# A mixture kernel on eight cores: a new order of steps, shorter warm-up pieces, and the second output half's residual added in PSUM

### What is the reference?

```python
x = x + xattn0(layernorm(x), ctx)      # 8 heads, windows of 256 queries x 16 keys, softmax
x = x + ffn0(layernorm(x))             # 8 token groups, h2 = (x @ W1.T + b1) @ W2.T + b2, no nonlinearity
x = x + xattn1(layernorm(x), ctx)      # 16 heads, sigmoid scores in place of softmax
x = x + soft_moe(layernorm(x))         # below
def soft_moe(x):
    xn, se = rms_norm(x), rms_norm(slot_embeds)      # slot_embeds: 8 experts x 128 slots
    logits = einsum('bsd,etd->bset', xn, se)
    dispatch = softmax(logits over s)
    slots = einsum('bsd,bset->betd', xn, dispatch)
    processed = gelu(slots @ w1) @ w2
    combine = softmax(logits over all slots)
    return einsum('bnd,bsn->bsd', processed, combine)
```

### What does the change do?

The list of steps is a new one; all but a few of its steps are those of the old list, in another order. WARM_UP, the matmuls in a piece, goes from 4 to 2, and there are nine pieces in place of eight. `sums_out` and `finish` become one step for each output half; the reciprocal is taken in two halves. Two new steps on VectorE, `res_scale` and `res_add`, multiply the residual of the second output half by the softmax denominators and add it to bank 7 between the two products mix.1.0 and mix.1.1, which then waits for it; `finish.1` is a single multiplication. In `rstd` GpSimd waits for its own previous result before it overwrites the tile that this was made from. In the new list TensorE runs mix.0.0, sums, mix.1.0, mix.0.1, mix.1.1; the first five loads are k0, ctx, w.0.0, q0, w.0.1 as before. Of the list, the diff below shows the first and last lines.

```diff
-WARM_UP = 4
+WARM_UP = 2
-ORDER = """fold.0.0 rstd.A.0 keys_out warm.0 warm.6 ld_k0 fold.0.1 warm.4 warm.2 rstd.A.1 ld_ctx warm.3 warm.5 keys ld_w.0.0 center
-stats.A.0 aggr.A.0 scores_max.0 values_out scores_out.0 heads_k_out warm.1 fold.0.2 fuse.0.0 ld_q0 softmax_sum.0 warm.7
-ld_w.0.1 softmax_rec.0 heads_k stats.A.1 fold.0.3 softmax_out.0 bias.0 heads_v_out aggr.A.1 rstd.B.0 ld_v0 fuse.0.1 softmax.0
-ld_xT.0 rstd.A.2 csplit.0 scores_max.1 values scores.0 fuse.0.2 scores_out.1 fuse.0.3 attend_out.0 stats.B.0 probsT_out.0
-heads_v softmax_sum.1 probsT.0 rstd.B.1 scores.1 ld_pack fold.1.0 attend.0 fuse.1.0 softmax_rec.1 l1_keys softmax.1 aggr.B.0
-softmax_out.1 l1_keys_out scores.2 ld_w.0.2 scores_max.2 l1_values_out rstd.A.3 rstd.C.0 rstd.B.2 scores_out.2 ld_x.0 probsT.1
-wqo_lo rstd.C.1 l1_values attend.1 normed.B.0 fuse.1.1 xT.B.0 fuse.1.2 scores.3 attend_out.1 stats.A.2 probsT_out.1 fold.1.1
...
-own ld_w.3.2 hidden.5.0 shift.6 hidden_out.4.1 hidden_out.5.0 hidden.5.1 hidden.6.0 hidden.6.1 hidden_out.5.1 ld_w.3.0 part.4
-hidden_out.6.0 shift.7 hidden.7.0 hidden.7.1 process.2.1 process.2.0 part.5 process.3.0 hidden_out.6.1 ld_w.3.3 process.3.1
-processedT.0 sums_out hidden_out.7.0 hidden_out.7.1 res processedT.1 mix.0.0 ld_w.3.1 e2.6 part.6 sums procT_out.0 mix.1.0
-ld_slot e2.7 procT_out.1 mix.0.1 mix.1.1 part.7 proc_out.0 fill.0 ld_slotT res_out proc_out.1 finish
+ORDER = """ld_k0 ld_ctx warm.0 warm.1 fold.0.0 warm.2 fold.0.1 warm.3 ld_w.0.0 warm.4 warm.5 warm.6 warm.7 keys ld_q0 keys_out center
+fuse.0.0 ld_w.0.1 stats.A.0 ld_x.0 warm.8 ld_w.0.2 ld_xT.0 ld_w.0.3 fuse.0.1 ld_v0 ld_x.1 heads_k aggr.A.0 fuse.0.2 rstd.A.0
+rstd.A.1 scores_max.0 scores_out.0 rstd.B.0 scores.0 values_out values rstd.A.2 ld_b2 ld_pack fuse.0.3 stats.A.1 ld_o0 ld_xT.1
+fold.0.2 heads_v probsT.0 scores.1 softmax_sum.0 aggr.A.1 softmax_rec.0 attend.0 ld_w.1.0 ld_kv1 l1_keys ld_w.1.1 bias.0
+heads_k_out fuse.1.0 fold.0.3 softmax.0 ld_w.1.3 softmax_out.0 heads_v_out ld_xT.2 probsT_out.0 scores_max.1 csplit.0
+attend_out.0 ld_w.1.2 scores_out.1 fuse.1.1 stats.B.0 rstd.A.3 fold.1.0 fold.1.1 aggr.B.0 l1_keys_out scores.2 xT.B.0
+softmax_sum.1 rstd.B.1 l1_values softmax.1 softmax_rec.1 normed.B.0 scores_max.2 stats.A.2 softmax_out.1 fold.1.3 rstd.C.0
...
+hidden.3.0 fill.1 shift.1 hidden.0.1 e2.1 hidden.1.1 shift.2 part.5 e2.2 shift.3 shift.5 e2.3 shift.4 own S_out.3 hidden.2.1
+shift.6 hidden_out.2.0 hidden.3.1 hidden.4.0 hidden_out.3.0 hidden_out.0.1 process.0.0 process.1.0 process.0.1 process.1.1
+shift.7 hidden_out.1.1 hidden_out.2.1 hidden_out.3.1 e2.4 e2.5 hidden.4.1 hidden.5.0 hidden.5.1 hidden_out.4.0 ld_w.3.3
+hidden_out.4.1 hidden.6.0 hidden.6.1 hidden_out.5.0 hidden_out.5.1 hidden_out.6.0 hidden.7.0 hidden.7.1 process.2.1
+hidden_out.6.1 process.2.0 hidden_out.7.0 process.3.0 process.3.1 hidden_out.7.1 processedT.0 res e2.6 processedT.1
+procT_out.0 e2.7 mix.0.0 procT_out.1 proc_out.0 sums res_scale sums_out.0 part.6 mix.1.0 res_add mix.0.1 sums_out.1 mix.1.1
+ld_w.3.1 fill.0 res_out part.7 proc_out.1 ld_slotT finish.0 finish.1
...
                 if ch != "D":
                     pool.wait_ge(st_ready[ch], 2 * g + 2)
+                    if g >= 1:
+                        pool.wait_ge(rs_ready[ch], g)
                     g_.tensor_scalar(sc["ve" + ch], sc["mv" + ch][:, 1:4:2], LN_EPS, None, ALU.add).then_inc(ve_ready[ch], 1)
                 pool.wait_ge(ve_ready[ch], g + 1)
                 rs = sc["rsA"][:, 2 * g:2 * g + 2] if ch == "A" else sc["rs" + ch]
...
                 dve.wait_ge(spread_psum, 1)
                 v_.tensor_tensor(l_s(m), l_s(m), psum[:, 6 * 512:8 * 512], ALU.add).then_inc(own_shift, 1)
-            def sums():
+            def sums(q):
                 dve.wait_ge(sum_psum, 1)
-                v_.reciprocal(rec[:, :], bank[3]).then_inc(rec_done, 1)
-
-            def finish():
-                dve.wait_ge(rec_done, 1)
+                part = slice(q * GT, (q + 1) * GT)
+                v_.reciprocal(rec[:, part], bank[3][:, part]).then_inc(rec_done, 1)
+
+            def res_scale():
                 dve.wait_ge(res_done, 1)
-                for q in range(2):
-                    part = slice(q * GT, (q + 1) * GT)
-                    dve.wait_ge(y_psum, q + 1)
-                    v_.tensor_tensor(y[:, part], bank[6 + q][:, part], rec[:, part], ALU.mult).then_inc(y_mul, 1)
-                    dve.wait_ge(y_mul, q + 1)
-                    v_.tensor_tensor(y[:, part], y[:, part], resT[:, part], ALU.add).then_inc(y_ready, 1)
+                dve.wait_ge(sum_psum, 1)
+                v_.tensor_tensor(resT[:, GT:2 * GT], resT[:, GT:2 * GT], bank[3][:, GT:2 * GT], ALU.mult).then_inc(res_scaled, 1)
+
+            def res_add():
+                dve.wait_ge(res_scaled, 1)
+                dve.wait_ge(y_half, 1)
+                v_.tensor_tensor(bank[7][:, GT:2 * GT], bank[7][:, GT:2 * GT], resT[:, GT:2 * GT], ALU.add).then_inc(res_added, 1)
+
+            def finish(q):
+                dve.wait_ge(rec_done, q + 1)
+                dve.wait_ge(res_done, 1)
+                part = slice(q * GT, (q + 1) * GT)
+                dve.wait_ge(y_psum, q + 1)
+                if q == 1:
+                    v_.tensor_tensor(y[:, part], bank[6 + q][:, part], rec[:, part], ALU.mult).then_inc(y_ready, 1)
+                    return
+                v_.tensor_tensor(y[:, part], bank[6 + q][:, part], rec[:, part], ALU.mult).then_inc(y_mul, 1)
+                dve.wait_ge(y_mul, 1)
+                v_.tensor_tensor(y[:, part], y[:, part], resT[:, part], ALU.add).then_inc(y_ready, 1)
-                     "S_out": slots, "w1": w1_, "scale": scale, "top": top_of, "topT_out": topT, "shift": shift, "sums_out": sums, "finish": finish}
+                     "S_out": slots, "w1": w1_, "scale": scale, "top": top_of, "topT_out": topT, "shift": shift, "sums_out": sums, "res_scale": res_scale, "res_add": res_add, "finish": finish}
             for name, *which in STEPS:
                 if name in steps:
                     steps[name](*which)
...
             def mix(q, half):
                 pe_.wait_ge(proc_done, half + 1)
+                if (q, half) == (1, 1):
+                    pe_.wait_ge(res_added, 1)
                 pe_.wait_ge(own_shift, SM)
                 pe_.wait_ge(e2_done, (half + 1) * (SM // 2))
                 for m in range(half * (SM // 2), (half + 1) * (SM // 2)):
...
                                   l_s(m)[:, at:at + GT], start=m == 0, stop=m == SM - 1, skip_group_check=True)
                 if half == 1:
                     last.then_inc(y_psum, 1)
+                elif q == 1:
+                    last.then_inc(y_half, 1)
```

More of the change, by code:

```diff
@@ L57 @@
-heads_v softmax_sum.1 probsT.0 rstd.B.1 scores.1 ld_pack fold.1.0 attend.0 fuse.1.0 softmax_rec.1 l1_keys softmax.1 aggr.B.0
-softmax_out.1 l1_keys_out scores.2 ld_w.0.2 scores_max.2 l1_values_out rstd.A.3 rstd.C.0 rstd.B.2 scores_out.2 ld_x.0 probsT.1
-wqo_lo rstd.C.1 l1_values attend.1 normed.B.0 fuse.1.1 xT.B.0 fuse.1.2 scores.3 attend_out.1 stats.A.2 probsT_out.1 fold.1.1
-ld_w.0.3 fold.1.3 fuse.1.3 aggr.A.2 probsT.2 fold.1.2 ffn.0 xT.B.1 xT_out.B.0 attend.2 ld_b2 stats.B.1 softmax_sum.2 ld_o0
@@ new lines @@
+fold.1.2 aggr.A.2 scores_out.2 fold.2.2 l1_values_out xT_out.B.0 fuse.1.2 stats.A.3 bias.1 probsT_out.1 ld_x.2 softmax.2
+probsT.1 wqo_lo rstd.B.2 aggr.A.3 se_scale fold.2.0 rstd.C.1 scores_max.3 softmax_sum.2 fuse.1.3 softmax_rec.2 softmax_out.2
+csplit.1 ffn_out.0 scores_out.3 attend_out.1 scores.3 stats.C.0 aggr.C.0 probsT_out.2 fold.2.1 stats.B.1 softmax.3 aggr.B.1
+ffn.0 ld_w.2.2 attend.1 probsT.2 attend_out.2 normed.B.1 normed.C.0 fuse.2.0 ld_xT.3 wqo attend.2 fuse.2.1 fold.2.3 fuse.2.2
+softmax_sum.3 softmax_rec.3 xT.B.1 softmax_out.3 xT_out.B.1 stats.B.2 twin xT_out.C.0 ld_x.3 fold.3.0 rstd.B.3 squares.1
@@ new lines @@
+probsT_out.3 xT.C.0 aggr.B.2 fuse.2.3 probsT.3 ffn.1 bias.2 normed.B.2 csplit.2 squares.0 ffn_out.1 stats.C.1 query_out.0
+attend_out.3 xT_out.B.2 query.0 attend.3 stats.B.3 xT.B.2 fold.3.2 aggr.C.1 fold.3.3 fold.3.1 fuse.3.0 sig.0.0 ffn.2 fuse.3.1
+aggr.B.3 se_out.0 xT.C.1 sig.0.1 sig_out.0.1 rstd.C.2 sig_out.0.0 normed.C.1 ffn_out.2 xT_out.C.1 fuse.3.2 query.1 fuse.3.3
+normed.B.3 sig_out.0.2 stats.C.2 aggr.C.2 se_out.2 val.0.1 se_out.1 val.0.0 rstd.D.0 sig_out.0.3 query_out.1 sig.1.0 bias.3
@@ new lines @@
+xT.C.2 normed.C.2 csplit.3 val_out.0.1 proj_out.0 stats.D.0 xT_out.C.2 rstd.C.3 xT_out.B.3 sig_out.1.1 xT.B.3 proj.0 ffn_out.3
+aggr.D.0 ffn.3 ld_w.2.0 sig.1.1 query.2 sig_out.1.0 sig_out.1.3 stats.C.3 aggr.C.3 sig_out.1.2 query_out.2 normed.C.3
+val_out.1.1 rstd.D.1 sig_out.2.0 ld_w.2.1 proj_out.1 val.1.1 val.1.0 sig.2.0 xT.C.3 proj.1 sig.2.1 sig_out.2.1 stats.D.1
+xT_out.C.3 normed.D.0 se_out.3 sig_out.2.2 aggr.D.1 sig_out.2.3 query.3 val.2.0 query_out.3 val.2.1 val_out.2.1 normed_out.D.0
+xT.D.0 xT_out.D.0 normed.D.1 sig.3.0 sig_out.3.1 proj_out.2 sig_out.3.0 ld_qo stats.D.2 normed_out.D.1 proj.2 sig.3.1
@@ new lines @@
```

(14 more changed lines are left out.)

### What did one profiled run look like?

The page is one execution under the profiler, slowest core; times in us unless marked ns, Lnnn a source line. Parts: engine busy times, 40 slices in busy tenths (PEclk is TensorE's granted clock), DMA queues, the critical chain, the costliest instruction groups (busy, mean ns, idle before and its releaser), DMA issues.

```text
span 195.0 us, 3425 instructions; the slowest of 8 cores (194.3 to 195.0 us)
## 1 busy us (share of the span) xinstructions
PE 188.6 (97%) x1324; PEld 159.7 (82%) x1324; DVE 112.4 (58%) x233; ACT 112.6 (58%) x196; POOL 45.0 (23%) x54
## 2 busy tenths in 40 slices
PE   7999999999979999998999999999999999999995
PEld 7999979999868878767899789889999984785662
DVE  0050698897884487487556696795895940000063
ACT  0064344669758274658515979739847956746600
POOL 1000112141611170312610020000000790900900
PEclk9999999999999999999999999999999999999999
DMA  5999999999910000010050000000000000000001
GB/s 146 257 296 313 339 331 326 348 327 318 289 52 0 0 3 0 0 59 0 0 218 0 0 5 0 0 0 3 0 0 3 0 0 0 0 2 3 0 0 54
DMA packets 5489, 18.01 MB, mean 92 GB/s; under 512 B 609, under 2 KB 1121, under 8 KB 5090
## 3 DMA queue, kind: packets, MB, share of 16 engines
q1 hardware_dynamic: 5474, 17.80, 28.4%
HBM read 17.54 MB, written 0.26 MB: 91 GB/s over the span
## 4 chain that ended last, share of the span: by engine, by line
PE 87%; ACT 5%; DVE 4%; issue 3%; POOL 1%; DVEq 0%; ACTq 0%; POOLq 0%
PE psum L291 13%; PE psum L1021 13%; PE psum L293 13%; PE psum L292 13%; PE psum L922 5%; PE psum L1153 4%; PE psum L1079 4%; PE psum L1251 4%; PE psum L901 3%; PE psum L989 2%; PE psum L1195 2%; PE psum L913 2%; PE psum L1095 2%; PE psum L1010 1%; DVE l_s L816 1%
## 5 line engine op out<-in xcount | busy, mean ns | idle before, releaser
L1021 PE MATMUL psum<-w12r 128*128 128x256 f32 x128 | 30.0, 381 | 0.2 <-DVE c_lo L634 0.2
L1021 PEld LDWEIGHTS psum<-w12r 128*128 128x128 f32 x128 | 23.5, 190 | 3.7 <-issue 0.8
L855 DVE RECIPROCAL rec<-psum 128x512 f32<-128x512 f32 x1 | 3.4, 3357 | 28.5 <-PE psum L1227 28.5
L291 PE MATMUL psum<-e_lo,xn_hi 128*128 128x256 f32 x64 | 18.3, 287 | 0.0
L292 PE MATMUL psum<-e_hi,xn_lo 128*128 128x256 f32 x64 | 18.1, 283 | 0.0
L293 PE MATMUL psum<-e_hi,xn_hi 128*128 128x256 f32 x64 | 18.1, 283 | 0.0
L456 POOL TENSOR_TENSOR part_sum<-part_sum,l_s 128x1024 f32<-128x1024 f32 x6 | 14.3, 2386 | 15.2 <-ACT l_s L600 14.6
L419 POOL TENSOR_SCALAR small<-small 128x2 f32<-128x2 f32 x12 | 3.4, 284 | 53.5 <-DVE small L654 53.5
L569 ACT ACTIVATE w12r<-w12r,w_neg 128x255 f32<-128x255 f32 x32 | 13.8, 496 | 2.9 <-DMA w12r<-in_fw 2.9
L644 DVE BATCH_NORM_STATS2 small<-xs 128x6 f32<-128x256 f32 x32 | 11.9, 413 | 6.4 <-DMA xs<-in_x 6.1
L291 PE MATMUL psum<-xTD_lo,se_hi 128*128 128x256 f32 (+1 forms) x44 | 15.5, 352 | 0.0
(11 more groups left out here) (180 smaller groups left out, 465.7 us busy)
## 6 DMA issues: line engine op xcount, KB each, us to landing
w12r<-in_fw SPq DMA_DIRECT2D x16, 512.0 KB, 16.2
xTA<-in_xT SPq DMA_DIRECT2D x4, 256.0 KB, 15.6
xs<-in_x SPq DMA_DIRECT2D x4, 256.0 KB, 15.7
slot_s<-in_slot SPq DMA_DIRECT2D x1, 1024.0 KB, 21.5
se_f<-in_slotT SPq DMA_DIRECT2D x1, 1024.0 KB, 22.1
w_f<-in_w SPq DMA_DIRECT2D x1, 1024.0 KB, 6.2
wo0s<-in_wo SPq DMA_DIRECT2D x1, 640.0 KB, 15.5
wk0s<-in_wk SPq DMA_DIRECT2D x1, 512.0 KB, 4.6
```

Of the source, the lines that this page charges most:

```text
L291: nc.tensor.matmul(outp, lhs[0], rhs[1], start=start, stop=False, skip_group_check=True)
L1021: last = mm(bank[5][:, m * D:(m + 1) * D], w12r[g % WBUFS][:, w1c + m * P:w1c + (m + 1) * P], w12r[g % WBUFS][:, w2c:w2c + D], start=c == ...
```

### What were the times without the change?

| | before |
|---|---|
| time, median of 3 (range) | 197.46 us (196.85 to 197.67) |
| profiled execution: its own time | 198.09 us |
| its span, slowest of 8 cores | 195.0 us (cores 194.3 to 195.0) |
| TensorE busy | 188.6 us (97%) |
| VectorE, ScalarE, GpSimd busy | 112.4, 112.6, 45.0 us |
| granted TensorE clock, all cores | 0.999 to 1.0 |
| loads and stores | 18.01 MB, nearly all in the first 57 us |

### What happened to the run time?

About level: a run takes 0.45% more time than it did.

| | before | after |
|---|---|---|
| time, median of 22 runs each (range) | 197.03 us (196.75 to 197.91) | 198.37 us (197.06 to 199.09) |
| ratio, 95% interval | | 1.0045 (1.0031 to 1.0059): slower |
| profiled execution: its own time, span | 198.09, 195.0 us | 197.06, 195.3 us |
| spans of the 8 cores | 194.3 to 195.0 us | 192.8 to 195.3 us |
| TensorE busy, records | 188.6 us, 1324 | 186.2 us, 1296 |

In every comparison here, executions in which some cores held a clock of about 0.86 or less are left out: four of the six with the idle time behind keys filled, one of the ten with the new end alone, none of any other kernel.

A forecast was written before the change was run, and what follows sets the result against it. TensorE was taken to bound the kernel, busy 188.6 of 195.0 us. From 197.46 us the sum took 0.8 us for the start and 0.35 us for the end, zero for the middle: about 196.3 us, range 194.8 to 198.2.

The forecast's parts named there:

- the start's sum: At the start, fuse.0.0 about 0.3 us earlier plus 0.5 us from a shorter warm-up piece behind it: about 0.8 us gained.
- TensorE then idles some 2.5 us and starts fuse.0.0 near 11.7: Between keys and fuse.0.0, TensorE waits for the fold; fuse.0.0 starts about 0.3 us earlier than before.
- one of two ways to 198.8 us: Behind keys, idle time drops the clock to the first records' rate, costing 2.5 us; chance 0.17 for slower, both ways together.
- 0.8 + 0.35: Gains in us booked for the start (0.8) and, net, for the kernel's end (0.35).
- The estimate that the shortened warm-up ends near 7.4 us: At the start, 32 warm-up records in place of 48 end near 7.4 us, with keys done near 9.2.
- The end: Behind the last mix, the second half's addition moves ahead of mix.1.1: 0.43 us less, about 0.1 lost at the store, net 0.35.
- Zero for the middle: Between 21 and 180 us, the changed order has only 2.8 us of TensorE idle time to gain from; taken as zero.
- The other rival: In the middle, the new order opens a wait where normalization chains feed TensorE: 2.5 us, 198.8 us; 0.17 for slower overall.

### Why was the prediction wrong?

Predicted were 196.3 us and, as the likeliest outcome, a kernel faster by more than 0.5%. Measured were 198.37 us against 197.03 us in the median, slower by 0.45% (0.31 to 0.59%), and 198.37 us lies outside the range of 194.8 to 198.2 us.

- **The main cause: the start's sum left out TensorE's clock.** The prediction let TensorE idle some 2.5 us between keys, the first product that needs loaded data, and the first feed-forward product, fuse.0.0, and booked 0.8 us of gain for the whole start. The step that failed is "TensorE then idles some 2.5 us and starts fuse.0.0 near 11.7", taken as if idle time ahead of a fixed arrival were free. The idle time came (2.04 us on the slowest core, fuse.0.0 at 11.49), but it let the granted clock fall to 1.2 GHz for about three microseconds, and fuse.0.0 took 3.62 us in place of 1.89. Before, a warm-up piece between the two products had left no idle time there. Over 22 runs, cores of the changed kernel that kept a clock of 1.000 took 193.2 us, cores at 0.991 took 195.15 us and cores at 0.983 took 196.8 us. With five warm-up pieces put into that idle time the clock was 1.000 on all cores of the two runs compared and the kernel was faster than before by 0.4% (0.25 to 0.63%); with two pieces more ahead of keys it stayed slower by 0.7%.
- **The fall had been named and was weighed too lightly.** It stood in the prediction as one of two ways to 198.8 us, in a chance of 0.17 for slower. On one core it went either way: 74 of 176 cores escaped it. But the metric is the slowest of eight cores, and with 102 of 176 cores hit, no run of 22 escaped. A risk of one core in two is a near certainty for the kernel.
- **The sum without the clock came near, its term for the start a little too large.** The kernel with the idle time filled is the changed one without the fall, and it gained 0.9 us (0.5 to 1.2) where the sum had 0.8 + 0.35. The end took 0.4 us of that, which leaves about 0.5 us for the start and the new order against 0.8 booked, a difference within that interval. Cores of the changed kernel that kept 1.000 seem to have gained more, 193.2 us against 194.6 us before; but the one with the shortest span had its weights early and so a short gap, so they aren't a fair sample. The estimate that the shortened warm-up ends near 7.4 us was late for the slowest core (6.5 us), and late even by the rows of the kernel before: 14 records by 4.0 us and 24 in the next four give 7.0 for 32. TensorE then waited for keys' operand, so this mattered nothing.
- **The end was right.** Taking the second half's residual addition off the end was put at 0.43 us, less 0.1 us for a later first store that holds up the last one, 0.35 us net. The new end alone on the old order gave 0.4 us (ratio 0.9980, 0.9964 to 0.9996). In the profiles VectorE is done 0.37 us sooner behind the last product, and what follows takes 0.1 us longer; that the store is the reason isn't shown.
- **Zero for the middle was right.** TensorE idled 2.82 us between 30 and 120 us before and 2.77 us after. The other rival, a new wait in the reordered middle, didn't show. The new order of the steps behind the start isn't the cause either: the old order with warm-up pieces of two, nothing else changed, took 198.35 us, with the same low clocks, on four of its eight profiled cores after idle time ahead of keys and not behind it. And the kernel with the idle time filled has the new order, and GpSimd's added wait in `rstd`, and was faster.

What stays open: how much the new order brings by itself. Over the six runs of the old order with short pieces 19 cores kept their clock, with a median of 193.9 us, and the changed kernel's lie at 193.2 us. The new end accounts for 0.4 us of these 0.7, which leaves a few tenths at most. Nor do the runs tell why one core's clock fell after 2.05 us of idle time and another's held after the same 2.05 us. That the observation behind it is free-running, as "TensorE: Matmul & The Clock Gate" in the Trainium skill says in Part 1, would do it, but no run here varied the phase.

### What carries over to other kernels?

Warm-up matmuls aren't done when the first real matmul can start: they also have to cover the idle time between the first real matmuls, as long as loads set their pace. Before cutting such "useless" work, write down the gaps that it leaves and what the stretch behind them costs at half the clock. And where the time is that of the slowest of eight cores, turn a chance for one core into a chance for any of eight before it is weighed: look at the spread of spans and clocks over the cores, not at the slowest core's profile alone.

### What did the runs show of the hardware?

- Whether an idle gap between the first matmuls (within the first 13 us) lets the clock fall goes with its length. In the profiles of the changed kernel, of the two with pieces added and of the old order with pieces of two, no gap up to 1.44 us brought a fall, and every gap above 2.05 us did (up to 2.68 us). Between 1.55 and 2.05 us it went either way: 1.72, 1.88 and once 2.05 us passed, and 1.55, 1.79, 1.82, 1.97, 2.03, 2.04 and once 2.05 us did not. On the slowest core of the changed kernel 2.04 us were enough right after 8.5 us in which TensorE had run but for 0.93 us.
- Once down, the clock came back after some three to four microseconds, or after about seven (mean clocks 0.991 and 0.983). Cores so hit ended 2.0 and 3.6 us later than the others: a loss this early isn't absorbed by anything behind it.
- The mean clock of 0.991 looks harmless on a page that prints tenths; in the slices of the page it is a single 6 in a row of nines.
- Halving VectorE's reciprocal in columns halved its time almost exactly: 3.36 us for 512 columns, 1.75 and 1.74 us for 256.
